# Attention gate rows: DMA broadcast and GpSimd multiply in place of one-hot matmuls and VectorE multiply

## What was changed

The one-hot tile, the spread matmuls (`gate_spread`) and VectorE's multiplies out of PSUM (`gate_rows`) go. SyncE stores the eight finished gate rows in the first row of the DRAM buffer `combine` (8 KB), and reads them back with two DMAs that broadcast them to 128 partitions, right into `wog`, once for each head. GpSimd multiplies `wog` in place with `woT`, in eight instructions of 128x512, after it has split the first five pieces of expert weights. `woT` moves out of the region of temporaries, since it is now read later. The output matmuls wait for `wog_ok`; the first transposes of v wait for the copy of the gate rows and of the modulation instead of the last multiply.

```diff
--- before.py
+++ after.py
@@ -138,9 +138,9 @@
                 where += (n + 31) // 32 * 32
             return made, where
 
-        (wmod, xn, sq, ohot, garow, gaab, gasg, woT, wnat), end = carve(R_tmp, [
-            ("wmod", [P, KC, 6 * D], F32), ("xn", [P, 4, D], F32), ("sq", [P, 2, BLK], F32), ("ohot", [B, B, P], F32),
-            ("garow", [B, D], F32), ("gaab", [B, D], F32), ("gasg", [B, D], F32), ("woT", [P, NH, D], F32), ("wnat", [P, 6, P], F32)])
+        (wmod, xn, sq, garow, gaab, gasg, wnat), end = carve(R_tmp, [
+            ("wmod", [P, KC, 6 * D], F32), ("xn", [P, 4, D], F32), ("sq", [P, 2, BLK], F32),
+            ("garow", [B, D], F32), ("gaab", [B, D], F32), ("gasg", [B, D], F32), ("wnat", [P, 6, P], F32)])
         assert end <= R_wo
 
         (h1hi, h1lo, qkvw, qkvhi), end = carve(R_dw, [
@@ -175,6 +175,7 @@
         identb = sb("identb", [P, P], BF16)
         aI = sb("aI", [P, NS_STEPS, P], BF16)
         ones = sb("ones", [P, P], F32)
+        woT = sb("woT", [P, NH, D], F32)
         w02 = sb("w02", [P, NH, 2 * P], F32)
         w1s = sb("w1s", [P, NH, P], F32)
         gatew = sb("gatew", [P, KC, E], F32)
@@ -230,7 +231,7 @@
 
             "ld_xa", "ld_xb", "ld_xc", "ld_mod", "ld_mod2", "ld_id", "ld_qkv", "ld_c", "ld_wn", "ld_w", "ld_raw0", "ld_raw1", "st_out",
 
-            "const", "silu_c", "mod_ps", "mod_sb", "mod_ok", "ohot_ok", "ga_ps", "ga_sb", "ga_ok", "wo_ok", "gb_ps", "gb_done", "wn_ss", "wn_ok",
+            "const", "silu_c", "mod_ps", "mod_sb", "mod_ok", "ga_ps", "ga_sb", "ga_ok", "wo_ok", "st_ga", "ld_ga", "wog_ok", "wn_ss", "wn_ok",
 
             "stat1", "agg1", "var1", "rs_ok", "xn_ok", "tr_ps", "h1_ok", "h1_hi", "h1_lo", "qw_hi", "qw_lo",
 
@@ -320,6 +321,13 @@
             sp.dma_start(w1s[:, :, :], w1_d).then_inc(S["ld_w"], 16)
             sp.dma_start(gatew[:, :, :], gate_d).then_inc(S["ld_w"], 16)
 
+            gate_rows = comb_d[0]
+            sp.wait_ge(S["ga_ok"], 4)
+            sp.dma_start(gate_rows.rearrange("(b d) -> b d", d=D), garow[:, :]).then_inc(S["st_ga"], 16)
+            sp.wait_ge(S["st_ga"], 16)
+            for h in range(NH):
+                sp.dma_start(wog[:, :, h, :], gate_rows.partition_broadcast(P).rearrange("p (b d) -> p b d", d=D)).then_inc(S["ld_ga"], 16)
+
             sp.wait_ge(S["dw_ps"], B)
             def weights(j):
                 if j >= 2:
@@ -332,6 +340,7 @@
                 wg, blk, c, tok = unit(n)
                 for half in range(2):
                     if n == half * (NBLK // 2) * CPG:
+                        sp.wait_ge(S["ld_ga"], 16 * NH)
                         sp.wait_ge(S["combT_ok"], 2 * (half + 1))
                         cols = slice(half * T // 2, (half + 1) * T // 2)
                         sp.dma_start(comb_d[:, cols], combT[:, cols]).then_inc(S["st_comb"], 16)
@@ -451,6 +460,11 @@
 
             for j in range(CPG):
                 split_weights(j)
+
+            po.wait_ge(S["wo_ok"], 1)
+            po.wait_ge(S["ld_ga"], 16 * NH)
+            for b in range(B):
+                po.tensor_tensor(wog[:, b, :, :], wog[:, b, :, :], woT[:, :, :], ALU.mult).then_inc(S["wog_ok"], 1)
 
             for g in range(NGRP):
                 po.wait_ge(S["x_sb"], NGRP * (NS_STEPS - 1) + g + 1)
@@ -730,16 +744,6 @@
                         last = pe_.transpose(bank(b % 2)[:, c * L + tl * P:c * L + (tl + 1) * P], xn[:, (b * TPB + tl) % 4, c * P:(c + 1) * P], ident[:, :])
                 last.then_inc(S["tr_ps"], 1)
 
-            def gate_spread(b):
-
-                pe_.wait_ge(S["ga_ok"], 4)
-                pe_.wait_ge(S["ohot_ok"], 1)
-                if b < 2:
-                    pe_.wait_ge(S["mod_sb"], 3)
-                else:
-                    pe_.wait_ge(S["gb_done"], b - 1)
-                mm(bank(2 + b % 2)[:, 0:D], ohot[:, b, :], garow[:, :], start=True, stop=True).then_inc(S["gb_ps"], 1)
-
             def turned(blk, kind):
 
                 if kind == 0:
@@ -749,7 +753,8 @@
                 for h in range(NH):
                     n = blk * 6 + kind * NH + h
                     if kind == 0 and blk == 0:
-                        pe_.wait_ge(S["gb_done"], B)
+                        pe_.wait_ge(S["ga_sb"], 1)
+                        pe_.wait_ge(S["mod_sb"], 2)
                     elif kind == 0:
                         pe_.wait_ge(S["at_sb_v"], NH * (blk - 1) + h + 1)
                     else:
@@ -810,9 +815,6 @@
                     for kc in range(KC):
                         last = mm(bank(2)[0:B, 0:D], scT[:, kc, :], wmod[:, kc, GA * D:(GA + 1) * D], start=(kc == 0), stop=(kc == KC - 1))
                     last.then_inc(S["ga_ps"], 1)
-                if 2 <= t < 6:
-                    gate_spread(2 * (t - 2))
-                    gate_spread(2 * (t - 2) + 1)
                 if t == NT:
                     fast_up(0)
                 if i in (2, 3) and blk >= 1:
@@ -999,6 +1001,7 @@
                 b = s
                 if b < B:
                     pe_.wait_ge(S["o_ok"], NH * (b + 1))
+                    pe_.wait_ge(S["wog_ok"], b + 1)
                     for tl in range(TPB):
                         t = b * TPB + tl
                         if b >= 1:
@@ -1099,13 +1102,6 @@
                 ve.wait_ge(done, base + 3)
                 ve.scalar_tensor_tensor(out=dst, in0=sign, scalar=-1.0, in1=mag, op0=ALU.add, op1=ALU.mult).then_inc(done, 1)
 
-            def gate_rows(b):
-
-                ve.wait_ge(S["gb_ps"], b + 1)
-                for h in range(NH):
-                    last = ve.tensor_tensor(wog[:, b, h, :], bank(2 + b % 2)[:, 0:D], woT[:, h, :], ALU.mult)
-                last.then_inc(S["gb_done"], 1)
-
             def q_out(blk):
 
                 for h in range(NH):
@@ -1156,9 +1152,6 @@
                 ve.wait_ge(S["sq_ok"], t + 1)
                 ve.tensor_reduce(ss[:, :, t], sq[:, t % 2, :].rearrange("p (a d) -> p a d", d=P), AX.X, ALU.add).then_inc(S["ss_ok"], 1)
                 if t == 0:
-                    ve.wait_ge(S["ld_id"], 16)
-                    ve.tensor_copy(ohot[:, :, :], bc(ident[0:B, 0:B].rearrange("p (b o) -> p b o", o=1), P)).then_inc(S["ohot_ok"], 1)
-
                     ve.wait_ge(S["mod_ps"], 2)
                     ve.tensor_copy(modc[:, SB_:GB + 1, :, :], psum_mod[:, SB_:GB + 1, :, :]).then_inc(S["mod_sb"], 1)
 
@@ -1172,10 +1165,6 @@
                 if t == 1:
                     ve.wait_ge(S["ld_wn"], 48)
                     ve.tensor_scalar(woT[:, :, :], woT[:, :, :], onw[:, 0:1], None, ALU.mult).then_inc(S["wo_ok"], 1)
-                    ve.wait_ge(S["wo_ok"], 1)
-                if 2 <= t < 6:
-                    gate_rows(2 * (t - 2))
-                    gate_rows(2 * (t - 2) + 1)
                 if t == 5:
                     stats(3)
                 if i == 0 and blk >= 2:
@@ -1183,6 +1172,7 @@
                 if i == 0 and blk >= 1:
                     scale_k(blk - 1)
                 if t == 9:
+                    ve.wait_ge(S["ld_id"], 16)
                     ve.tensor_copy(identb[:, :], ident[:, :]).then_inc(S["const"], 1)
                     for k in range(NS_STEPS):
                         ve.tensor_scalar(aI[:, k, :], ident[:, :], NS[k][0], None, ALU.mult).then_inc(S["const"], 1)
@@ -1205,6 +1195,7 @@
             ve.tensor_scalar(lrz[:, :, :], lrz[:, :, :], BASE_LR_INV, None, ALU.add).then_inc(S["lr_z"], 1)
             ve.wait_ge(S["lr_z"], 1)
             ve.scalar_tensor_tensor(out=lra[:, :, :], in0=lrz[:, :, :], scalar=-1.0, in1=lrz[:, :, :], op0=ALU.mult, op1=ALU.max).then_inc(S["lr_z"], 1)
+            ve.wait_ge(S["st_ga"], 16)
             scale_k(NBLK - 1)
             q_out(NBLK - 2)
             through_gate(0)
```

## The program it belongs to

```python
x = L0_attn_x                                   # (8, 256, 256): B, L, D
mod = (_silu(L0_c) @ L0_wmod).reshape(8, 6, 1, -1)
sa, ca, ga, sb, cb, gb = (mod[:, i] for i in range(6))
ga = (2 * (ga >= 0) - 1) * jnp.maximum(jnp.abs(ga), 0.25)   # one row of 256 for each batch item
gb = (2 * (gb >= 0) - 1) * jnp.maximum(jnp.abs(gb), 0.25)
h = _layernorm(x) * (1 + ca) + sa
# attention: silu(h @ w_qkv.T); k, q normalised; gradients of a two-head fast-weight SwiGLU;
# five Newton-Schulz steps in bf16 on the 48 gradients (128 x 128); new weights applied to q;
# RMS norm times o_norm_w; then o @ w_o.T
x = x + ga * attention(h)
h = _layernorm(x) * (1 + cb) + sb
x = x + gb * ffn(h)                              # 16 experts, top 6, and a shared one
```

## Where the time went without the edit

| what | value |
|---|---|
| median of 3 executions | 719.37 us (716.83 to 720.38) |
| profiled execution: span | 715.6 us |
| TensorE (PE) busy | 668.4 us, 93% |
| VectorE (DVE) busy | 482.1 us, 67% |
| ScalarE (ACT) busy | 347.5 us, 49% |
| GpSimd (POOL) busy | 211.9 us, 30% |
| the 16 one-hot matmuls of the spread, TensorE | 5.4 us busy together |
| the 16 multiplies into `wog`, VectorE | 5.6 us busy together, the last ends near 50.5 us |
| first output matmul that reads `wog` | 242.9 us |
| VectorE's combine out of PSUM in the Newton-Schulz steps, 128x512 | 691 ns each |
| high half of h1 for tiles 6 and 7, ScalarE | ends at 41.9 us |
| moved by DMA | 41.48 MB, mean 58 GB/s |

### Profiler output for the unedited kernel

The page is one execution under the profiler, slowest core; times in us unless marked ns, Lnnn a source line. Parts: engine busy times, 40 slices in busy tenths (PEclk is TensorE's granted clock), DMA queues, the critical chain, the costliest instruction groups (busy, mean ns, idle before and its releaser), DMA issues.

```text
span 715.6 us, 11552 instructions
## 1 busy us (share of the span) xinstructions
PE 668.4 (93%) x4132; PEld 570.2 (80%) x4132; DVE 482.1 (67%) x958; ACT 347.5 (49%) x758; POOL 211.9 (30%) x210
## 2 busy tenths in 40 slices
PE   3989889779998799999999999999999999999997
PEld 2768779769997588877888888888888888888885
DVE  3787788959997378767545766566655666655555
ACT  2367669869998984573223232232322322323222
POOL 1345767954018665214200340012200321000000
PEclk9989999979999799999999999999999999999999
DMA  8000000011000000023002331224321332122223
GB/s 313 1 0 1 1 1 1 1 65 48 3 2 2 1 1 0 1 93 105 25 29 82 103 118 60 71 82 126 85 72 65 111 115 84 61 64 60 69 72 120
DMA packets 20472, 41.48 MB, mean 58 GB/s; under 512 B 3360, under 2 KB 3616, under 8 KB 20288
## 3 DMA queue, kind: packets, MB, share of 16 engines
q1 hardware_dynamic: 19392, 37.65, 16.7%
q10 hardware_dynamic: 832, 2.43, 0.9%
q0 software_dynamic: 192, 0.66, 0.2%
HBM read 38.50 MB, written 2.23 MB: 57 GB/s over the span
## 4 chain that ended last, share of the span: by engine, by line
PE 73%; ACT 9%; DVE 8%; POOL 3%; issue 3%; DMA 3%; ACTq 0%; DVEq 0%; POOLq 0%
PE ps L970 36%; PE ps L1041 18%; ACT junk L634 3%; PE ps L804 2%; PE ps L909 2%; PE ps L910 2%; PE ps L898 2%; PE ps L834 2%; PE ps L885 2%; DMA qkvw<-in_qkvw 2%; PE ps L921 1%; ACT junk L584 1%; PE ps L988 1%; PE ps L1007 1%; DVE sq L1155 1%
## 5 line engine op out<-in xcount | busy, mean ns | idle before, releaser
L705 ACT ACTIVATE sgm<-ps,zero 128x512 f32<-128x512 f32 x100 | 68.9, 690 | 273.1 <-PE ps L970 273.1
L970 PE MATMUL ps<-h2hi,whi 128*128 128x512 f32 x400 | 156.1, 390 | 0.0
L970 PE MATMUL ps<-h2lo,whi 128*128 128x512 f32 x400 | 155.7, 389 | 0.0
L970 PE MATMUL ps<-h2hi,wlo 128*128 128x512 f32 x400 | 155.6, 389 | 0.0
L1446 DVE TENSOR_TENSOR am<-sgm,ps 128x512 f32<-128x512 f32 x88 | 60.5, 688 | 136.9 <-ACT sgm L705 136.8
L447 POOL CAST whi<-raw 128x768 fp32r<-128x768 f32 x25 | 22.0, 879 | 237.1 <-DMA raw<-in_moew 235.8
L970 PEld LDWEIGHTS ps<-h2lo,whi 128*128 128x128 f32 x400 | 75.1, 188 | 15.6
L970 PEld LDWEIGHTS ps<-h2hi,whi 128*128 128x128 f32 x400 | 75.1, 188 | 15.6
L970 PEld LDWEIGHTS ps<-h2hi,wlo 128*128 128x128 f32 x400 | 75.1, 188 | 15.4
L1041 PE MATMUL ps<-ahi,whi 128*128 128x512 f32 x200 | 77.9, 390 | 0.1
L1041 PE MATMUL ps<-ahi,wlo 128*128 128x512 f32 x200 | 77.8, 389 | 0.0
(11 more groups left out here) (204 smaller groups left out, 1244.8 us busy)
## 6 DMA issues: line engine op xcount, KB each, us to landing
raw<-in_moew SPq DMA_DIRECT2D x25, 384.0 KB, 3.9
cw<-combine SPq DMA_DIRECT2D x32, 256.0 KB, 3.2
cw<-combine SPq DMA_DIRECT2D x16, 224.0 KB, 3.0
cw<-combine SPq DMA_DIRECT2D x16, 192.0 KB, 2.8
cw<-combine SPq DMA_DIRECT2D x16, 160.0 KB, 2.7
cw<-combine SPq DMA_DIRECT2D x16, 128.0 KB, 2.9
out<-x1T SPq DMA_DIRECT2D x8, 256.0 KB, 3.6
cw<-combine SPq DMA_DIRECT2D x16, 96.0 KB, 2.7
```

What stands on the lines that cost most here:

```text
L705: ac.activation(sgm[:, n % 2, :], gate_bank(n), ACT.Silu, bias=zero[:, :]).then_inc(S["e_sg"], 1)
L970: last = mm(o, w_, a_[:, kc, tok], start=(kc == 0 and k == 0), stop=(kc == KC - 1 and k == 2))
```

## Timing with the edit

Run time went down by 0.61%.

| | before | after |
|---|---|---|
| median of 20 executions | 718.51 us (715.12 to 722.89) | 713.44 us (710.33 to 716.90) |
| ratio, 95% interval | | 0.9939 (0.9921 to 0.9956) |
| profiled execution: span | 715.6 us | 714.3 us |
| first gradient matmul | 98.9 us | 93.7 us |
| first output matmul | 242.9 us | 239.2 us |

The kernel is 5.07 us faster. Executions of one kernel lie up to 8 us apart, so the two profiled ones differ by 1.3 us at their ends and yet by 5.2 us where the gradient stage begins. The stage of the change has to be compared by itself, from one event to another.

A forecast was written before the change was run, and what follows sets the result against it. TensorE and VectorE, alternating between 35 and 52 us, were taken to bound the projection stage. From 719.4 us, 4.5 us saved and 0.3 us added gave 715.2, stated as 715.0 us; range 710.8 to 719.2.

The forecast's parts named there:

- TensorE and VectorE alternate there: Between 35 and 52 us TensorE is busy 15.17 and VectorE 14.73 of 17 us, taking turns with spreads and multiplies.
- three rows of the chain: Projection stage: 1.06 and 1.79 us of spreads plus 0.67 us of multiplies leave the chain, together 3.5 us.
- the 1.79 us for the last spreads: Last pair of spreads on the chain, held up by VectorE's multiplies: 1.79 us counted as removed.
- the 0.67 us booked for them: VectorE's multiplies on the chain of the projection stage: 0.67 us counted as removed.
- two reasons for the raise: Projection starting at 48.18 us needs only h1's low half; it took 3.87 us against 2.14 us next: 4.5 us carried.
- ScalarE's norm squares and the h1 chain: Projection stage: said to bind next once the 16 matmuls and 16 multiplies are removed.
- the pace from 52 us on as unchanged: From about 52 us remaining VectorE, ScalarE and GpSimd hand-overs set the pace, so 4.5 us is carried through.
- Booked at 0.3 us: Charge for the added store, two broadcast loads and eight GpSimd multiplies, the latter inside GpSimd's 42.26 us idle before 212.62.
- forecast 1.16 us: Each of eight GpSimd multiplies, as its 128x512 additions; about 9.3 us in all from 170.4 us.
- The forecast rival: GpSimd multiplies and broadcast writes slow Newton-Schulz and projection work, the saving lost in VectorE's later backlog: 723.5 us; slower 0.06.

## Afterwards

### Why the prediction was right

**The main cause.** The gain is VectorE's multiplies leaving the projection stage. With only VectorE's work put back into the changed kernel (the 16 multiplies, read from SBUF, nothing waiting for them before the output stage) it took 719.77 us, a ratio of 1.0021 to the kernel before: the whole gain was gone. With only TensorE's 16 spread matmuls put back it took 715.05 us, a ratio of 0.9942, against 0.9939 for the change itself. VectorE's own place in the stage says the same. Its normalisation for tile 8 starts here, before and after:

```profile
52.27 0.73 DVE L1091 TENSOR_SCALAR xn<-x,mv,rstd 128x256 f32<-128x256 f32 x2
```

```profile
49.46 0.73 DVE L1094 TENSOR_SCALAR xn<-x,mv,rstd 128x256 f32<-128x256 f32 x2
```

Counted from TensorE's transposes behind tile 1, an event just ahead of the change (30.25 us before, 30.44 us after), that is 22.0 us before and 19.0 us after. It is 22.0 us with six of the eight row spreads taken away and the multiplies kept, 21.9 to 22.0 us with the multiplies put back from SBUF, and 20.3 us with the spreads alone put back.

**What bounds the stage.** The prediction said that TensorE and VectorE alternate there and that both carried the removed work. VectorE carried it; TensorE's part was mostly a wait and a slower clock. Of its spreads only the first pair of rows counted, ahead of tile 3 (1.06 us). The last spreads before:

```profile
45.34 1.79 PE L741 MATMUL ps<-garow,ohot 8*128 8x256 f32 x4 [1.30 <-DVE wog L1106]
```

They wait 1.30 us until VectorE's multiplies have freed the PSUM bank. In them the granted clock falls from 1.00 to 0.50, so that four matmuls take 1.79 us, where the first four took 1.06 us, and tile 6 behind them takes 3.87 us. With the spreads put back alone, nothing waits there: the last two groups of spreads (2.1 us) fill the time in which TensorE otherwise waits for h1, the modulated input of tile 6 (2.07 us in the kernel after), the clock stays at 1.00, and tile 6 takes 2.2 us.

**The sum on the chain.** The prediction added three rows of the chain, 1.06 + 0.67 + 1.79 = 3.5 us (the first of them stands at 32.80 us, ahead of the stretch from 35 to 52 us that it names), and raised this to 4.5 us because tile 6 could start earlier and run faster. Measured: 5.4 us in the stage and 5.07 us in the whole. The total came near partly by luck. The step that was mis-sized is the 1.79 us for the last spreads: as matmuls they were worth next to nothing (all 16 together cost 1.3 us), and VectorE's multiplies were worth far more than the 0.67 us booked for them (put back from SBUF they cost 4.8 us in the stage). The two errors cancelled. Of the two reasons for the raise one held: tile 6 starts 11.9 us behind the transposes instead of 17.6 us, but its 12 matmuls still take 3.59 us, where 3.87 us stood on the chain before. Better book-keeping would split the 5.4 us so: 1.2 us until ScalarE writes the h1 of tiles 6 and 7 (10.1 us behind the transposes before, 8.8 us after), and 4.2 us from there to `identb`, a copy that VectorE makes behind tile 9 (26.0 us before, 21.8 us after). Two groups of multiplies of 1.4 us lie in the second part. The other 1.4 us are waits and the clock, and the runs do not part them.

**What stays open.** The multiplies put back from SBUF do not cost their time by the same route as in the kernel before. There TensorE was itself late and did not wait at tile 8. With the multiplies put back it waits 3.07 us for VectorE's normalisation, and then takes 4.22 us for tile 8 at a granted clock of 0.50. So that VectorE's work carries the gain is shown; how its 3.0 us became 5.4 us in the kernel before is read from the chain and not tested by itself.

**What binds next.** Forecast: ScalarE's norm squares and the h1 chain. The chain after shows just that: norm squares to 39.28 us, `h1T`, `h1hi`, then GpSimd's low half and square root. This is why the early multiplies were free: without those of tiles 2 and 3 VectorE idles 3.48 us before tile 4, and with the late eight multiplies alone the kernel was as slow (719.33 us) as with all sixteen (719.77 us).

**What is carried through.** The prediction took the pace from 52 us on as unchanged. From VectorE's `identb` to the first gradient matmul it was 32.5 us before and 32.6 us after. In the two profiled executions the lead shrinks later, from 5.2 us at the first gradient to 3.7 us at the first output matmul, which is 144.0 us behind the first gradient before and 145.5 us after. The granted clock from 97 to 170 us was 0.93 before and 0.88 after. The shrinking is not tied to the change: over the eight kernels profiled, this distance is 143.6 to 144.1 us where the gradients start at 98 us or later, and 145.1 to 145.5 us where they start before 97 us. The changed kernel with nothing but its wait before the first transposes of v put back started them at 98.0 us and needed 144.1 us. Why is open, and the interval of the gain (0.9921 to 0.9956, about 3.2 to 5.7 us) does not tell whether the lead of 5.4 us arrives whole.

**What was added.** Booked at 0.3 us, and no cost shows. GpSimd's multiplies took 1.28 us each (forecast 1.16 us) and ended 31.79 us before its next task; without them the kernel took 714.39 us, a ratio of 0.9937. VectorE's combines out of PSUM, 691 ns before, were 692 ns beside them. The Trainium skill, page "GPSIMD Engine Reference", section "1. Specifications", says that GpSimd shares its SBUF interfaces with VectorE, and that they collide where VectorE's instruction has two SBUF inputs or runs in a 2-port mode. The trace agrees on both sides. The combines, with one input in PSUM, kept their length. Four multiplies with both inputs in SBUF took 2.54 instead of 1.43 us beside GpSimd's scaling of q, while those out of PSUM took 1.41 us at the same place in the kernel before. So part of what VectorE's work cost when it was put back (1.1 of 4.8 us) is this collision, which the kernel before did not have.

**The other side.** The forecast rival, in which GpSimd and the broadcast slow other work, would have shown a longer Newton-Schulz stretch: 70.0 us before, 70.5 us after, 71.2 us without the multiplies. The 2 MB landed in 6.8 us a piece while nothing else used the DMA engines. The forecast of 715.0 us lies 1.6 us above the measured 713.44 us; 0.9 us of this is the time of the kernel before, 719.37 us over 3 executions and 718.51 us over 20.

### What to carry to other kernels

Where two engines hand work to and fro, ask of each piece on the chain whether it is work or a place in a queue: the same spreads that filled 1.79 us of the chain cost almost nothing once the other engine's multiplies were gone. Work that is needed nearly 200 us later should not stand in the fixed order of the engine that sets the pace; move it to one that idles, and look for the idle time (here 42 us of GpSimd) before the first reader. Compare one stage between two profiles from an event just ahead of the change: counting from the start mixes in time that the change has nothing to do with (here this event stood anywhere from 28.3 to 33.4 us).

### What had not been expected of the hardware

Taking TensorE's work away can cost its clock. With six of the eight row spreads gone and the multiplies kept, TensorE waited 5.01 us and then ran at a granted clock of 0.53 from 48.9 to 55 us; its 12 matmuls took 3.89 instead of 2.14 us, and the kernel showed no gain (718.87 us, a ratio of 1.0005). With the eight late multiplies put back from SBUF a wait of 3.05 us was followed by a granted clock of 0.57 and 4.21 instead of 2.37 us for the 12 matmuls behind it. The Trainium skill, page "TensorE: Matmul & The Clock Gate", section "Part 1: The HAM clock gate", says that the array falls to half its clock after idling and comes back when it is busy; these two runs agree: TensorE worked on, and the clock was 1.00 again from 55 us in the first and from 59 us in the second. In both the wait cost nearly 2 us more behind it. The reverse shows too: with the 16 spread matmuls put back TensorE had no wait ahead of tile 6, kept a clock of 1.00, and did that tile in 2.2 us, where the kernel without them waited 2.07 us and needed 3.59 us. Not every wait has this price: behind one of 1.75 us a projection took 2.14 us.
